# One attention and expert layer: identity behind x, first keys in two pairs of tiles, first turned half of the FFN in two banks

## The chip, the cores and the metric

The kernel runs on the 8 cores of one Trainium2 chip, cores 0 to 3 on one die and 4 to 7 on the other. Every core runs the same program on its own tokens and the cores never talk to each other. The metric is the time of the slowest core, in device microseconds. All times below are microseconds (us) unless they say ns.

## What is computed

One transformer layer: x + attention(layernorm(x)), then x + FFN(layernorm(x)).

```
def _L0_attn_ref(x, ...):                       # x is (4, 1024, 256), 16 heads of 16
    q, k, v = x @ Wq.T + bq, x @ Wk.T + bk, x @ Wv.T + bv
    q = softmax(q, axis=-1)                     # over the 16 channels of a head
    k = softmax(k, axis=-2)                     # over the 1024 tokens
    state = einsum('bhnd,bhne->bhde', k, v)     # 16x16 for each head
    out = einsum('bhnd,bhde->bhne', q, state)
    out = layernorm(out) * ln_g + ln_b
    return out @ Wo.T + bo

def _L0_ffn_ref(x, ...):                        # 16 experts of 128, top 4; one shared FFN of 512
    routed = sum over experts of combine[:, e] * (relu(x @ up_e.T)**2 @ down_e.T)
    return routed + relu(x @ shared_up.T)**2 @ shared_down.T
```

## The kernel before

Each core owns 512 tokens (4 tiles of 128) of one sequence and also reads the 512 others of that sequence, since the softmax of the keys goes over all 1024. Tiles 0 to 3 are its own (half 0), tiles 4 to 7 the others (half 1). `C` is 256 channels, so every product over channels has `KC` = 2 steps of 128 (called k when summed over, c when they are output channels).

Products are done in three passes for accuracy: a value a is split in a_hi (rounded) and a_lo = a - a_hi, and w_hi by a_hi, w_lo by a_hi and w_hi by a_lo are summed. ScalarE (ACT) makes the hi parts, VectorE (DVE) the lo parts of activations, GpSimd (POOL) the lo parts of weights (L1154, L1159).

The program is written out by hand for each engine, in the engine's order, with semaphores. What bears on the change, in the order of the program:

- **Loads.** SyncE (SP) starts the loads one after another: x tiles 0 and 1, tiles 2 and 3, the weights of the keys (raw_k), tiles 4 and 5, tiles 6 and 7, the weights of the queries (raw_q), small tables, then the rest. The 128x128 identity that TensorE (PE) needs for its turns (transposes) is started by ACT on its own queue (L748).
- **Norm of x.** DVE: statistics of two tiles as they land (L874, L836), then `ln_norm` (L856 to L863), a refinement of 1/sqrt with one small instruction for each tile (L856), then the normalised tiles xn (L867); tiles 1 and 7 are normalised by ACT (L661). Order on DVE: tiles 0, 2, 3, statistics of tiles 4 to 7, `x_low(0)`, `ln_norm("x2")`, tiles 4, 5, 6.
- **Warm-up.** PE runs `warm(n, bank)`, n products of ones by ones with no use but to keep it busy (L298), 16, then 3 behind the statistics of tiles 0 and 1, then 5 behind those of tiles 2 and 3.
- **Turn and keys of half 0.** `x_turn(0)` turns tiles 0 to 3 (L305), channels 0 to 127 of all four into one bank of PSUM, then channels 128 to 255 into another. `x_high(0)` (ACT, L667) copies each bank to xT_hi, `x_low(0)` (DVE, L881) makes xT_lo, and `key(0)` makes the keys with 12 products of 512 columns (L315). `query(0)`, `x_turn(1)`, `query(1)` and `key(1)` follow (L344, L305, L315).
- **The middle.** Exponent and sums of the keys, state, attention, output projection.
- **Turn of the FFN's input.** The normalised x1 (tiles `fn`, in the memory of q_tok) is turned in two halves of two tiles: `f_turn(j)` (L458) writes both channel halves into one bank, `f_high(j)` (ACT, L700) makes f_hi of the whole bank, `f_low(j)` (DVE, L981) f_lo. Around it stand `x1_turn` (L481), the router's `gate(j)` (L471) and `up_by_half(j, chunks)`, the first products of the FFN for the first four chunks of 128 hidden units (L509, 6 products of 256 columns for each chunk and half).
- **The FFN.** 20 chunks, `up` and `down`, all 512 tokens at a time (L509, L544, L555), and the output.

## Time and profile before

| what | value |
| --- | --- |
| time, median of 3 runs (lowest to highest) | 109.06 (108.58 to 109.28) |
| the profiled execution's own time | 109.07 |
| its span on the slowest core (core 7); on all cores | 107.3; 106.2 to 107.3 |
| PE busy | 101.7 (95%), 598 matmul passes |
| DVE busy, ACT busy, POOL busy | 78.1, 52.1, 36.7 |
| chain that ended last: PE, DMA, DVE, ACT | 86%, 5%, 3%, 2% |
| clock granted to TensorE | 1.00 in all slices of the page |

The span runs from a core's first instruction to its last. Busy time of PE is not work at its peak, since the warm-up products count too. The chain goes back from the last instruction to whatever released each step, so its lines say which engine set the end.

### The profile page before, as it was taken

To read this page: it belongs to the slowest core of one execution; us is meant where nothing else is said; L and a number is where in the kernel's file an instruction comes from. 1 tells how busy PE (TensorE), PEld (TensorE's weight loads), DVE (VectorE), ACT (ScalarE), POOL (GpSimd) and SP (SyncE) were. 2 spreads that over 40 slices of the span, in tenths; PEclk is the share of its full clock that TensorE was granted. 3 is DMA by queue.
4 is the path that set the end of the run, shared out by engine and by line. 5 is a ranking of instruction groups with operands and counts; after the bars stand their busy time and mean duration, and the time that the engine had idled before them with its cause. 6 is when DMAs were issued, how large, how long until landed. Compare 5 with 4: busy or idle time off the path is not lost.

```text
span 107.3 us, 1746 instructions; the slowest of 8 cores (106.2 to 107.3 us)
## 1 busy us (share of the span) xinstructions
PE 101.7 (95%) x598; PEld 88.4 (82%) x598; DVE 78.1 (73%) x204; ACT 52.1 (49%) x114; POOL 36.7 (34%) x35
## 2 busy tenths in 40 slices
PE   6988899999999999999999999999999999999990
PEld 6985589879999899797988888888888888888880
DVE  0279999897946788962489165996999997777481
ACT  4034728669745347645692864463646532222200
POOL 0001490459696400019200074564477530000000
PEclk9999999999999999999999999999999999999999
DMA  2989999200600700002740038899953600000005
GB/s 62 213 190 287 374 270 309 76 0 0 177 21 0 186 15 0 0 0 47 199 137 14 12 77 187 200 272 270 257 212 116 275 0 0 0 6 0 0 0 196
DMA packets 4360, 12.50 MB, mean 116 GB/s; under 512 B 624, under 2 KB 1136, under 8 KB 3968
## 3 DMA queue, kind: packets, MB, share of 16 engines
q1 hardware_dynamic: 4208, 12.33, 40.7%
q8 instruction: 5, 0.08, 0.3%
q10 hardware_dynamic: 144, 0.07, 0.2%
q14 instruction: 3, 0.02, 0.1%
HBM read 11.83 MB, written 0.56 MB: 115 GB/s over the span
## 4 chain that ended last, share of the span: by engine, by line
PE 86%; DMA 5%; DVE 3%; ACT 2%; issue 1%; SPq 0%; DVEq 0%
PE bank L509 27%; PE bank L544 23%; PE bank L387 7%; PE bank L315 6%; DMA x_tok<-x 5%; PE bank L446 3%; PE bank L344 3%; PE bank L555 3%; PE bank L298 2%; PE bank L434 2%; PE bank L471 1%; PE bank L305 1%; PE bank L379 1%; ACT f_hi L700 1%; PE bank L400 1%; PE bank L426 1%
## 5 line engine op out<-in xcount | busy, mean ns | idle before, releaser
L1159 POOL TENSOR_TENSOR w_lo<-raw_f,w_hi 128x512 fp32r<-128x512 f32 x20 | 25.7, 1295 | 35.5 <-ACT w_hi L689 22.7
L720 ACT ACTIVATE xT_hi<-bank 128x512 fp32r<-128x512 f32 x20 | 12.0, 600 | 21.7 <-DVE bank L1055 21.6
L1062 DVE TENSOR_TENSOR xT_lo<-bank,xT_hi 128x512 fp32r<-128x512 f32 x20 | 13.6, 682 | 3.4 <-ACT xT_hi L720 3.3
L509 PE MATMUL bank<-f_hi,w_hi 128*128 128x512 f32 (+1 forms) x48 | 13.5, 364 | 0.5 <-ACT f_hi L700 0.5
L509 PE MATMUL bank<-f_lo,w_hi 128*128 128x512 f32 (+1 forms) x48 | 13.3, 358 | 0.0
L509 PE MATMUL bank<-f_hi,w_lo 128*128 128x512 f32 (+1 forms) x48 | 13.1, 353 | 0.0
L689 ACT ACTIVATE w_hi<-raw_f 128x512 fp32r<-128x512 f32 x20 | 12.2, 625 | 0.0
L298 PE MATMUL bank<-ones_c 128*128 128x128 f32 x70 | 10.5, 311 | 1.3 <-DVE eps_c L1066 1.1
L1055 DVE SCALAR_TENSOR_TENSOR bank<-bank,e_chan 128x512 f32<-128x512 f32 x16 | 11.2, 699 | 0.5
L298 PEld LDWEIGHTS bank<-ones_c 128*128 128x128 f32 x70 | 9.9, 224 | 1.5 <-DVE eps_c L1066 1.1
L544 PE MATMUL bank<-xT_lo,w_hi 128*128 128x512 f32 x36 | 11.1, 389 | 0.0
L544 PE MATMUL bank<-xT_hi,w_lo 128*128 128x512 f32 x36 | 11.1, 389 | 0.0
L544 PE MATMUL bank<-xT_hi,w_hi 128*128 128x512 f32 x36 | 11.1, 389 | 0.0
L509 PEld LDWEIGHTS bank<-f_hi,w_hi 128*128 128x128 f32 x48 | 8.3, 189 | 2.0 <-ACT f_hi L700 0.9
L509 PEld LDWEIGHTS bank<-f_lo,w_hi 128*128 128x128 f32 x48 | 8.5, 188 | 1.7 <-DVE f_lo L981 0.4
L509 PEld LDWEIGHTS bank<-f_hi,w_lo 128*128 128x128 f32 x48 | 8.5, 188 | 1.3
L1051 DVE SCALAR_TENSOR_TENSOR e_chan<-bank,e_tok 128x512 f32<-128x512 f32 x8 | 5.5, 687 | 3.8 <-PE bank L509 3.8
L387 PE MATMUL bank<-e_tok,xn 128*128 128x128 f32 x64 | 7.7, 277 | 0.2 <-ACT e_tok L678 0.2
L544 PEld LDWEIGHTS bank<-xT_lo,w_hi 128*128 128x128 f32 x36 | 6.8, 188 | 1.4
L544 PEld LDWEIGHTS bank<-xT_hi,w_hi 128*128 128x128 f32 x36 | 6.8, 188 | 1.4
L544 PEld LDWEIGHTS bank<-xT_hi,w_lo 128*128 128x128 f32 x36 | 6.8, 188 | 1.4
L387 PEld LDWEIGHTS bank<-e_tok,xn 128*128 128x128 f32 x64 | 7.4, 192 | 0.5 <-ACT e_tok L678 0.5
(156 smaller groups left out, 174.3 us busy)
## 6 DMA issues: line engine op xcount, KB each, us to landing
raw_f<-weights SPq DMA_DIRECT2D x10, 512.0 KB, 8.3
e_tok<-g_dram SPq DMA_DIRECT2D x2, 1024.0 KB, 6.5
x_tok<-x SPq DMA_DIRECT2D x4, 256.0 KB, 6.1
xn<-g_dram SPq DMA_DIRECT2D x1, 1024.0 KB, 9.8
xn<-g_dram SPq DMA_DIRECT2D x1, 512.0 KB, 7.0
row_c<-rows SPq DMA_DIRECT2D x1, 392.0 KB, 7.7
raw_k<-weights SPq DMA_DIRECT2D x1, 256.0 KB, 6.8
raw_q<-weights SPq DMA_DIRECT2D x1, 256.0 KB, 7.8
```

What stands on the lines that cost most here:

```text
L298: pe.matmul(bank[:, at, 0:P], ones_c[:], ones_c[:], start=True, stop=True)
L315: mm = pe.matmul(bank[:, K_BANK[h][c], :], w[:, at:at + P], a[:, k, h * TOK:(h + 1) * TOK], start=first, stop=last)
L344: mm = pe.matmul(dst, a[:, k, t * P:(t + 1) * P], w[:, w_at + k * C:w_at + (k + 1) * C], start=first and n == 0, stop=n == 3 * KC - 1, ski ...
L387: mm = pe.matmul(bank[:, XE_BANK[c][k], c * P:(c + 1) * P], xn[:, t, k * P:(k + 1) * P], e_tok[:, t, c * P:(c + 1) * P], start=t == 0, sto ...
L509: mm = pe.matmul(bank[:, HID_BANKS[j % len(HID_BANKS)], tokens], w[:, at:at + P], a[:, k, tokens], start=n == 0, stop=n == 3 * KC - 1)
L544: mm = pe.matmul(bank[:, DOWN_BANKS[c], :], w[:, col:col + P], part[:, j % HB, :], start=j == 0 and n == 0, stop=j == CH - LATE - 1 and n ...
L689: a.activation(w_hi[:, f_columns(j)], f_raw(j), ACT.Copy).then_inc(f_w_hi, 1)
L720: a.activation(y_hi[:, j % HB, :], y, ACT.Copy).then_inc(y_hi_done, 1)
L1051: v.scalar_tensor_tensor(out=u[:, j % HB, :], in0=hid, scalar=0.0, in1=g_of(e), op0=ALU.max, op1=ALU.mult).then_inc(weighed, 1)
L1055: v.scalar_tensor_tensor(out=bank[:, Y_BANKS[j % YR], :], in0=hid, scalar=0.0, in1=u[:, j % HB, :], op0=ALU.max, op1=ALU.mult).then_inc(ro ...
L1062: v.tensor_tensor(y_lo[:, j % HB, :], bank[:, Y_BANKS[j % YR], :], y_hi[:, j % HB, :].bitcast(F32), ALU.subtract).then_inc(y_lo_done, 1)
L1159: g.tensor_tensor(w_lo[:, f_columns(j)], f_raw(j), w_hi[:, f_columns(j)].bitcast(F32), ALU.subtract).then_inc(f_w_lo, 1)
```

## The change

Six edits, all in the order or the shape of instructions:

1. The identity is loaded by SP, third in its queue, behind the four own tiles of x; ACT issues no DMA.
2. `x_turn(0)` becomes `x_turn_pair(0)` and `x_turn_pair(1)`: tiles 0 and 1 with both channel halves in one bank, tiles 2 and 3 in the other. `x_high_pair`, `x_low_pair` and `key_pair` follow the pairs, so that the keys of half 0 take 24 products of 256 columns in place of 12 of 512.
3. On ACT the copy of raw_q stands ahead of `ln_root("x2")`, on POOL the work behind the lo parts of the queries' weights waits for DVE's tile 6 (`xn_dve` 6), and on DVE the refinement of four tiles takes two dependent instructions in place of four.
4. The warm-up is 14, 3, 4 in place of 16, 3, 5, and 3 in place of 4 ahead of `f_turn(0)`.
5. `f_turn(0)` writes its channel halves into two banks (4 and 3), and `f_high(0)` and `f_low(0)` work on each by itself, 256 columns at a time.
6. `f_turn(1)` stands ahead of the last chunk of `up_by_half(0, ...)`, so behind two chunks of it and not three.

```
-        FT_BANK = (4, 2)
+        FT_BANK = ((4, 3), (2, 2))
...
             sp.dma_start(x_tok[:, 2:4, :], own[:, 2:4, :]).then_inc(x_in[1], 16)
+            sp.dma_start(ident_c[:], identity).then_inc(ident_in, 16)
             sp.dma_start(raw_k[:], weights[:, 0:PIECE]).then_inc(k_in, 16)
...
+            def x_turn_pair(j):
+                for c in range(KC):
+                    for t in (2 * j, 2 * j + 1):
+                        if c == 0:
+                            pe.wait_ge(*xn_ready(t))
+                        mm = pe.transpose(bank[:, XT_BANK[0][j], c * 2 * P + (t % 2) * P:c * 2 * P + (t % 2 + 1) * P],
+                                          xn[:, t, c * P:(c + 1) * P], ident)
+                mm.then_inc(xT_full, 1)
...
+            def key_pair(j, w, a):
+                pe.wait_ge(xT_lo_done if a is xT_lo else xT_hi_done, j + 1)
+                tokens = slice(j * 2 * P, (j + 1) * 2 * P)
+                for c in range(KC):
+                    for k in range(KC):
+                        at = K_W + k * C + c * P
+                        mm = pe.matmul(bank[:, K_BANK[0][c], tokens], w[:, at:at + P], a[:, k, tokens],
+                                       start=j == 0 and w is w_hi and a is xT_hi and k == 0,
+                                       stop=j == 1 and a is xT_lo and k == KC - 1, skip_group_check=True)
...
-            warm(16, 7)
+            warm(14, 7)
...
-            warm(5, 7)
+            warm(4, 7)
             pe.wait_ge(ident_in, 16)
-            x_turn(0)
-            key(0)
+            x_turn_pair(0)
+            x_turn_pair(1)
+            pe.wait_ge(k_w_hi, 1)
+            for j in range(2):
+                key_pair(j, w_hi, xT_hi)
+            pe.wait_ge(k_w_lo, 1)
+            for j in range(2):
+                key_pair(j, w_lo, xT_hi)
+            for j in range(2):
+                key_pair(j, w_hi, xT_lo)
...
-            warm(4, WARM_BANK)
+            warm(3, WARM_BANK)
             f_turn(0)
             warm(2, WARM_BANK)
             up_by_half(0, range(1))
             gate(0)
-            up_by_half(0, range(1, EARLY))
+            up_by_half(0, range(1, EARLY - 1))
             f_turn(1)
+            up_by_half(0, range(EARLY - 1, EARLY))
...
             def f_high(j):
-                act.wait_ge(fT_full, j + 1)
-                a.activation(f_hi[:, :, j * 2 * P:(j + 1) * 2 * P],
-                             bank[:, FT_BANK[j], :].rearrange("p (k n) -> p k n", k=KC), ACT.Copy).then_inc(fT_hi, 1)
+                if j == 0:
+                    for c in range(KC):
+                        act.wait_ge(fT_full, c + 1)
+                        a.activation(f_hi[:, c, 0:2 * P], bank[:, FT_BANK[0][c], 0:2 * P], ACT.Copy).then_inc(fT_hi, 1)
...
-            act.dma_start(ident_c[:], identity).then_inc(ident_in, 16)
...
-            x_high(0)
-            ln_root("x2")
+            for j in range(2):
+                x_high_pair(j)
             act.wait_ge(q_in, 16)
             a.activation(w_hi[:, Q_W:Q_W + PIECE], raw_q[:], ACT.Copy).then_inc(q_w_hi, 1)
+            ln_root("x2")
...
+                if hi - lo > 2:
+                    then(v.tensor_tensor(r[:, 2], r[:, 1], r[:, 1], ALU.mult))
+                    last = v.tensor_tensor(r[:, 2], r[:, 2], r[:, 3], ALU.mult)
...
+            pool.wait_ge(xn_dve, 6)
```

The instructions move as follows. First PE at the turn and the keys of half 0, before; bank is PSUM, and what stands in brackets are the semaphores that the first instruction of a row waits for:

```order
L305 MATMUL bank<-ident_c,xn 128x128 [waits xn_dve,ident_in]
L305 MATMUL bank<-ident_c,xn 128x128 [waits xn_act]
L305 MATMUL bank<-ident_c,xn 128x128 [waits xn_dve] x2
L305 MATMUL bank<-ident_c,xn 128x128 x4
L315 MATMUL bank<-xT_hi,w_hi 128x512 [waits xT_hi_done,k_w_hi]
L315 MATMUL bank<-xT_hi,w_hi 128x512 [waits xT_hi_done] x3
L315 MATMUL bank<-xT_hi,w_lo 128x512 [waits xT_hi_done,k_w_lo]
```

And the same place after:

```order
L307 MATMUL bank<-ident_c,xn 128x128 [waits xn_dve,ident_in]
L307 MATMUL bank<-ident_c,xn 128x128 [waits xn_act]
L307 MATMUL bank<-ident_c,xn 128x128 x2
L307 MATMUL bank<-ident_c,xn 128x128 [waits xn_dve] x2
L307 MATMUL bank<-ident_c,xn 128x128 x2
L327 MATMUL bank<-xT_hi,w_hi 128x256 [waits xT_hi_done,k_w_hi]
L327 MATMUL bank<-xT_hi,w_hi 128x256 x3
L327 MATMUL bank<-xT_hi,w_hi 128x256 [waits xT_hi_done]
L327 MATMUL bank<-xT_hi,w_hi 128x256 x3
L327 MATMUL bank<-xT_hi,w_lo 128x256 [waits xT_hi_done,k_w_lo]
```

Only two turns stand behind tile 3's first one, where four did, and the first four products need tiles 0 and 1 alone. Next ACT from its start to the turn of half 1, before:

```order
L748 DMA ident_c<-identity 128x128
L749 ACT_TABLE_LOAD
L636 ACTIVATE root<-mv,eps_c 128x2 [waits var_ready,ones_set]
...
L667 ACTIVATE xT_hi<-bank 128x512 [waits xT_full] x2
L636 ACTIVATE root<-mv,eps_c 128x4 [waits var_ready]
L638 ACTIVATE root<-root 128x4 [waits log_ready]
L760 ACTIVATE w_hi<-raw_q 128x512 [waits q_in]
L661 ACTIVATE xn<-x_tok,root 128x256 [waits norm_ready]
```

And after:

```order
L785 ACT_TABLE_LOAD
L662 ACTIVATE root<-mv,eps_c 128x2 [waits var_ready,ones_set]
...
L692 ACTIVATE xT_hi<-bank 128x2x256 [waits xT_full] x2
L796 ACTIVATE w_hi<-raw_q 128x512 [waits q_in]
L662 ACTIVATE root<-mv,eps_c 128x4 [waits var_ready]
L664 ACTIVATE root<-root 128x4 [waits log_ready]
L687 ACTIVATE xn<-x_tok,root 128x256 [waits norm_ready]
```

The two copies to xT_hi keep their size, the copy of raw_q moved ahead of the root of tiles 4 to 7. Last PE at the FFN's second turn, behind the third chunk's first half, before:

```order
L509 MATMUL bank<-f_lo,w_hi 128x256 [waits fT_lo]
L509 MATMUL bank<-f_lo,w_hi 128x256
L509 MATMUL bank<-f_hi,w_hi 128x256 [waits f_w_lo,f_w_hi]
L509 MATMUL bank<-f_hi,w_hi 128x256
L509 MATMUL bank<-f_hi,w_lo 128x256 x2
L509 MATMUL bank<-f_lo,w_hi 128x256 [waits fT_lo]
L509 MATMUL bank<-f_lo,w_hi 128x256
L458 MATMUL bank<-ident_c,q_tok 128x128 [waits fn_dve]
L458 MATMUL bank<-ident_c,q_tok 128x128 [waits fn_act]
L458 MATMUL bank<-ident_c,q_tok 128x128 x2
L481 MATMUL bank<-ident_c,x_tok 128x128 [waits x1_done]
```

And after:

```order
L525 MATMUL bank<-f_lo,w_hi 128x256 [waits fT_lo]
L525 MATMUL bank<-f_lo,w_hi 128x256
L472 MATMUL bank<-ident_c,q_tok 128x128 [waits fn_dve]
L472 MATMUL bank<-ident_c,q_tok 128x128 [waits fn_act]
L472 MATMUL bank<-ident_c,q_tok 128x128 x2
L525 MATMUL bank<-f_hi,w_hi 128x256 [waits fT_hi,f_w_lo,f_w_hi]
L525 MATMUL bank<-f_hi,w_hi 128x256 [waits fT_hi]
L525 MATMUL bank<-f_hi,w_lo 128x256 x2
L525 MATMUL bank<-f_lo,w_hi 128x256 [waits fT_lo]
L525 MATMUL bank<-f_lo,w_hi 128x256
L495 MATMUL bank<-ident_c,x_tok 128x128 [waits x1_done]
```

The turn of the second half moved ahead of the six products of the fourth chunk.

## Rows read from the trace of the kernel before

**Rows 1.** Span and mean granted clock of the fastest core.

```profile
core 4: 106.2 us, clock 1.000
```

**Rows 2.** DMA of core 7, 0 to 8 us: a queue, and an issue with its us to landing.

```profile
q10 hardware_dynamic: 144, 0.07, 2.8%
...
raw_q<-weights SPq DMA_DIRECT2D x1, 256.0 KB, 7.8
```

**Rows 3.** Timeline of PE, core 7, first half: start us, us, what, idle before.

```profile
8.88 0.55 PE L305 MATMUL bank<-ident_c,xn 128*128 128x128 f32 x2
9.87 1.09 PE L305 MATMUL bank<-ident_c,xn 128*128 128x128 f32 x6 [0.45 <-DVE xn L867]
11.30 1.36 PE L315 MATMUL bank<-xT_hi,w_hi 128*128 128x512 f32 x4 [0.34 <-ACT xT_hi L667]
12.50 1.09 PE L315 MATMUL bank<-xT_hi,w_lo 128*128 128x512 f32 x4
...
14.46 0.47 PE L344 MATMUL bank<-w_hi,xT_hi 128*128 128x256 f32 x2
...
15.97 1.04 PE L305 MATMUL bank<-ident_c,xn 128*128 128x128 f32 x8
```

**Rows 4.** Timeline of ACT, core 7, first half.

```profile
10.56 1.09 ACT L667 ACTIVATE xT_hi<-bank 128x512 fp32r<-128x512 f32 x2 [0.99 <-PE bank L305]
...
12.34 0.62 ACT L760 ACTIVATE w_hi<-raw_q 128x512 fp32r<-128x512 f32 x1
...
21.08 0.69 ACT L673 ACTIVATE e_chan<-bank,k_top 128x512 f32<-128x512 f32 x1 [0.92 <-DVE k_top L892]
```

**Rows 5.** Timeline of DVE, core 7, the same stretch.

```profile
6.41 0.75 DVE L874 BATCH_NORM_STATS2 stats<-x_tok 128x6 f32<-128x256 f32 x2 [0.46 <-DMA x_tok<-x]
...
11.98 1.28 DVE L881 TENSOR_TENSOR xT_lo<-bank,xT_hi 128x512 fp32r<-128x512 f32 x2
13.18 0.81 DVE L856 TENSOR_SCALAR root<-root 128x1 f32<-128x1 f32 x4
...
14.60 1.20 DVE L867 TENSOR_SCALAR xn<-x_tok,mv,root 128x256 f32<-128x256 f32 x3
```

**Rows 6.** Timeline of POOL, core 7, the same stretch.

```profile
13.03 1.28 POOL L1154 TENSOR_TENSOR w_lo<-raw_q,w_hi 128x512 fp32r<-128x512 f32 x1 [1.55 <-ACT w_hi L760]
```

**Rows 7.** Timeline of PE, core 7, the FFN's turns.

```profile
43.13 0.61 PE L458 MATMUL bank<-ident_c,q_tok 128*128 128x128 f32 x4
...
44.43 0.50 PE L509 MATMUL bank<-f_hi,w_hi 128*128 128x256 f32 x2 [0.24 <-ACT f_hi L700]
...
45.15 0.50 PE L509 MATMUL bank<-f_lo,w_hi 128*128 128x256 f32 x2
...
48.54 0.60 PE L458 MATMUL bank<-ident_c,q_tok 128*128 128x128 f32 x4
...
49.82 0.50 PE L509 MATMUL bank<-f_hi,w_hi 128*128 128x256 f32 x2 [0.25 <-ACT f_hi L700]
...
50.55 0.51 PE L509 MATMUL bank<-f_lo,w_hi 128*128 128x256 f32 x2
```

**Rows 8.** Timeline of ACT, core 7, the same stretch.

```profile
47.53 0.60 ACT L695 ACTIVATE q_tok<-x_tok,root 128x256 f32<-128x256 f32 x1 [0.92 <-DVE root L863]
49.17 0.60 ACT L700 ACTIVATE f_hi<-bank 128x512 fp32r<-128x512 f32 x1 [1.04 <-PE bank L458]
```

**Rows 9.** Timeline of DVE, core 7, the same stretch.

```profile
43.43 0.88 DVE L961 SCALAR_TENSOR_TENSOR x_tok<-bank,root,x_tok 128x256 f32<-128x256 f32 x2
44.41 0.69 DVE L981 TENSOR_TENSOR f_lo<-bank,f_hi 128x512 fp32r<-128x512 f32 x1
```

**Rows 10.** Timeline of DVE, core 7: two operations of 256 columns that read a bank.

```profile
24.44 0.74 DVE L916 TENSOR_TENSOR o_gain<-o_gain,bank 128x256 f32<-128x256 f32 x2
```

**Rows 11.** Timeline of ACT, core 4: a load that came late.

```profile
19.05 0.63 ACT L689 ACTIVATE w_hi<-raw_f 128x512 fp32r<-128x512 f32 x1 [0.62 <-DMA raw_f<-weights]
```

**Rows 12.** Busy time by stretch, core 7 (PE, PEld, DVE, ACT, POOL, then granted clock, DMA).

```profile
106.00:107.00 1.00, 0.00 (x0) 0.00 (x0) 0.00 (x0) 0.00 (x0) 0.00 (x0) 0.98 0.35 118
```

More of the change, by code:

```diff
@@ L318, in key_pass, with key @@
                     mm.then_inc(k_full, 1)
-            def key(h):
-                pe.wait_ge(k_w_hi, 1)
-                if h == 0:
-                    for c in range(KC):
-                        key_pass(h, c, w_hi, xT_hi)
-                    pe.wait_ge(k_w_lo, 1)
-                    for c in range(KC):
-                        key_pass(h, c, w_lo, xT_hi)
-                    for c in range(KC):
-                        key_pass(h, c, w_hi, xT_lo)
-                else:
-                    for c in range(KC):
-                        key_pass(h, c, w_hi, xT_hi)
-                        key_pass(h, c, w_lo, xT_hi)
-                        key_pass(h, c, w_hi, xT_lo)
+            def key():
+                for c in range(KC):
+                    key_pass(c, w_hi, xT_hi)
+                    key_pass(c, w_lo, xT_hi)
+                    key_pass(c, w_hi, xT_lo)
             def tokens_by_weights(dst, a_hi, a_lo, t, w_at, first, lo_ready=None):
@@ L514, in up_by_half @@
             def up_by_half(h, chunks):
-                pe.wait_ge(fT_hi, h + 1)
+                if h == 1:
+                    pe.wait_ge(fT_hi, KC + 1)
                 for j in chunks:
@@ L571, in _ @@
             query(1)
-            key(1)
+            key()
             prepare_wo()
@@ L698, in f_high @@
             def f_high(j):
-                act.wait_ge(fT_full, j + 1)
-                a.activation(f_hi[:, :, j * 2 * P:(j + 1) * 2 * P],
-                             bank[:, FT_BANK[j], :].rearrange("p (k n) -> p k n", k=KC), ACT.Copy).then_inc(fT_hi, 1)
+                if j == 0:
+                    for c in range(KC):
+                        act.wait_ge(fT_full, c + 1)
+                        a.activation(f_hi[:, c, 0:2 * P], bank[:, FT_BANK[0][c], 0:2 * P], ACT.Copy).then_inc(fT_hi, 1)
+                else:
+                    act.wait_ge(fT_full, KC + 1)
+                    a.activation(f_hi[:, :, 2 * P:4 * P], bank[:, FT_BANK[1][0], :].rearrange("p (k n) -> p k n", k=KC),
+                                 ACT.Copy).then_inc(fT_hi, 1)
             def relu(j):
@@ L853, in ln_norm @@
                 r = root[:, :, lo:hi]
-                for n in range(hi - lo):
-                    one = slice(n, n + 1)
-                    last = v.tensor_scalar(r[:, 2, one], r[:, 1, one], r[:, 1, one], r[:, 3, one], ALU.mult, ALU.mult)
+                if hi - lo > 2:
+                    then(v.tensor_tensor(r[:, 2], r[:, 1], r[:, 1], ALU.mult))
+                    last = v.tensor_tensor(r[:, 2], r[:, 2], r[:, 3], ALU.mult)
+                else:
+                    for n in range(hi - lo):
+                        one = slice(n, n + 1)
+                        last = v.tensor_scalar(r[:, 2, one], r[:, 1, one], r[:, 1, one], r[:, 3, one], ALU.mult,
+                                               ALU.mult)
                 then(last)
@@ L979, in f_low @@
                 at = slice(j * 2 * P, (j + 1) * 2 * P)
-                dve.wait_ge(fT_hi, j + 1)
-                v.tensor_tensor(f_lo[:, :, at], bank[:, FT_BANK[j], :].rearrange("p (k n) -> p k n", k=KC),
-                                f_hi[:, :, at].bitcast(F32), ALU.subtract).then_inc(fT_lo, 1)
+                dve.wait_ge(fT_hi, KC + j)
+                if j == 0:
+                    for c in range(KC):
+                        last = v.tensor_tensor(f_lo[:, c, at], bank[:, FT_BANK[0][c], 0:2 * P],
+                                               f_hi[:, c, at].bitcast(F32), ALU.subtract)
+                else:
+                    last = v.tensor_tensor(f_lo[:, :, at], bank[:, FT_BANK[1][0], :].rearrange("p (k n) -> p k n", k=KC),
+                                           f_hi[:, :, at].bitcast(F32), ALU.subtract)
+                last.then_inc(fT_lo, 1)
             def route_scores():
@@ L1079, in _ @@
             ln_var("x2")
-            x_low(0)
+            for j in range(2):
+                x_low_pair(j)
             ln_norm("x2")
```

35 lines of the change are left out of this document (25 added, 10 removed).

## The prediction, made before the changed kernel ran

> **What bounds the kernel now.** I read the chain that ended last first: 86% of it is PE, and from the first product of the FFN on PE's timeline shows no idle time up to its last product. So the FFN's chunks cannot be shortened by moving things, and what counts is only how early PE gets there and how much it idles on the way. Two places are left. The first is the start: until 11.30 PE waits for a chain of loading, statistics, norm, turn and copy. The timeline of PE shows 0.45 of idle time ahead of tile 2 and 0.34 ahead of the first key product, both put down to DVE or ACT [rows 3]. The second is the turn of the FFN's input, where PE idles 0.24 and 0.25 for f_hi and then again a little for f_lo [rows 7]. The cores differ only by the start: core 4 spans 106.2 [rows 1] and core 7 107.3, and it is the landing of tiles 2 and 3 that differs. On core 7 DVE idles 0.46 for them, to 6.41 [rows 5]. All other work moves with PE, so a shift at one of these places should reach the end. The profiled execution took 109.07 with a span of 107.3, 1.77 around it, and stands at the median (109.06). The sum is made on core 7 and against 109.07.
>
> **Part 1, the identity behind x.** Today its 144 packets run on their own queue q10 while x is still coming. They take 2.8% of 16 engines' time over 8 us [rows 2], which is 0.028 x 8 = 0.22 on each engine. All of it has passed before tiles 2 and 3 land. Behind x it no longer stands in their way, and DVE can use up to its 0.46 of idle time [rows 5]. So the gain is between 0 (the slowest engine of the 16 is late for another reason) and 0.46; I take 0.20, next to the packets' own time. What it may cost: every later issue of SP comes one issue later, but the bytes ahead of raw_k, of tiles 4 to 7 and of raw_q are the same. raw_q was issued at about 3.1 and landed 7.8 later, at 10.9 [rows 2]; its copy moves from 12.34 to about 11.4, so it stays in time. The identity itself is wanted at 8.88 [rows 3], over 2 us behind the landing of x.
>
> The row shows a queue of its own that took its share while SP's queue was full. The Trainium skill (DMA: Bandwidth & Descriptors, "Queues, rings and completion order" and "Issuing engines are not separate DMA queues") says that each DMA engine takes turns between queues by packet and that a second issuing engine saves only issue time. By that rule the identity's packets delay x's one for one, and the sum would take the whole 0.22; nothing else here hangs on it.
>
> **Part 2, the keys in pairs.** Tile 3's first turn starts when DVE has its xn, about 10.19 (the second of the six in the row from 9.87 [rows 3]; each takes 0.33 behind a wait, and ACT starts at 10.56 [rows 4] when it is through). In the new order two more turns of tiles 2 and 3 stand between it and ACT, 0.17 and 0.11 apart by that row, so x_high_pair(1) starts at about 10.79 in place of 10.56, a loss of 0.23. But it is then the only copy that is left. Tiles 0 and 1 are turned at 8.88 to 9.6 and copied from about 9.7 to 10.3, so their four products run from 10.6 to 11.1 while PE waits for the second copy. From a copy's start to the first product it is 0.74 (10.56 to 11.30 [rows 3, 4]), or 0.65 where f_hi was waited for; so the second pair's four products start at 11.44 to 11.53 and take 0.58 (0.34 for the first two behind a wait and 0.24 for the next, as at 44.43 [rows 7]). The hi pass ends at 12.02 to 12.11 where it ended at 12.50: 0.39 to 0.48 sooner, because the old one waited for two copies with 512 columns each behind them. The other 16 products of 256 columns cost 0.12 each, as the twelve from 14.46 to 15.97 (0.126 with their start) [rows 3], so 1.92 to 2.0, against 1.96 for eight of 512. The keys end at about 13.98 in place of 14.46. I take **0.48**, bounds 0.30 and 0.55.
>
> What could take it back is what is late next. xT_lo: DVE makes it at 11.98, in order behind the statistics of tiles 4 to 7, until 13.26 [rows 5]; the second pair's lo products come at about 13.5, so there is 0.2 to spare. The queries' w_lo: POOL had it at 14.31 [rows 6], which would bind at 13.98. That is what moving the copy of raw_q ahead of ln_root pays for: the copy at 11.4, POOL until about 13.3. ln_root("x2") stands behind that copy now and would start at 11.95 in place of 11.90; DVE wants the root at 13.18 only. xn of tiles 4 to 6 ended at 15.80 [rows 5] and x_turn(1) comes at 15.97 - 0.48 = 15.49, so without an edit tile 6 would be late by 0.3. Four small instructions in 0.81 [rows 5] become two in about 0.40 (a quarter of the 0.81 each), which puts xn of tile 6 at 15.39, just in time; POOL's o_bias moves out of this stretch, which can only help. The new wait on POOL holds o_bias, bv_heads and the lo part of chunk 0; they start about 0.8 later than 14.30 and end near 17, while PE wants o_bias at 20.5 and chunk 0's lo part waited for ACT until 19.1 anyway. So these edits cost nothing and earn nothing by themselves.
>
> **Part 3, the warm-up.** Two products fewer at the start and one fewer ahead of the turn are four and two passes of 0.11. Ahead of x_turn PE stood ready at 8.88 and tile 0 was ready at 8.73, so one fewer gives 0.1 there, of which nothing is left at tile 2 (9.87, a wait for DVE). Zero.
>
> **Part 4, the first turned half.** f_turn(0) runs at 43.13 [rows 7], and stays there since it follows the norm. Its first bank is full 0.2 earlier, and with copies of 256 columns f_hi would be complete at about 44.2 in place of 44.38, its first part at 43.9. PE's first four products can run 0.4 earlier. But the next two want f_lo, and DVE is busy with residual(1) until 44.31 [rows 9]: f_low(0) can start at about 44.25 to 44.33 and its two operations take 0.74 [rows 10] in place of 0.69 from 44.41 [rows 9]. f_lo is ready at 45.0 to 45.07 against 45.10. So the two banks move the products at 45.15 [rows 7] by **0.05** (0 to 0.1), and PE waits for DVE where it waited for ACT.
>
> **Part 5, f_turn(1) sooner.** Before, f_turn(1) and x1_turn(1) were the only work over the copy at 49.17 to 49.77 [rows 8], and PE idled to 49.82; f_lo held it until 50.55 again, where two pairs of 0.34 and 0.24 would have been through at 50.40 [rows 7]. Now the fourth chunk (0.80 behind turns) lies over the copy too. PE comes to the turn 0.72 earlier, at 47.8, but ACT's fn of tile 3 ends at 48.13 [rows 8], held by DVE's chain behind f_low(0), so the turn ends near 48.5 less part 4's 0.05. Then 0.80 for the chunk and 0.43 for x1_turn: PE starts the second half's first chunk at 49.65, f_hi is there at 49.3 and f_lo at 50.0 (wanted at 50.2), so nothing waits. The lo products come at about 50.2 where they came at 50.55. The places together give **0.40**, bounds 0.2 and 0.5.
>
> **Sum.** 0.20 + 0.48 + 0.40 = 1.08, so 109.07 - 1.08 = 107.99; I say **108.0**. That a measurement can tell it from no change takes about 1%, and this is just that.
>
> **Rivals.** First, the identity does nothing for the slowest core and the turn gives its lower bound: 109.07 - 0.40 - 0.20 = 108.5. For it: tiles 2 and 3 need not be late because of 64 KB. Against it: 0.22 of every engine's time.
>
> Second, a load becomes the bound. On core 4 ACT waited 0.62 for the third raw_f chunk at 19.05 [rows 11], and the keys' exponent stands behind that copy. If such landings do not move, a core whose start was late reaches 19.05 to 19.5 sooner and waits there. Core 7 has 0.92 of idle time on ACT ahead of the first exponent [rows 4], so it would lose 0.1 to 0.3 of the start's 0.68: 108.2.
>
> Third, more than summed: tiles 2 and 3 gain the full 0.46 and the others their upper bounds, 109.07 - 0.46 - 0.55 - 0.50 = 107.56.
>
> Fourth, slower: the shorter warm-up costs the clock. PE would idle four passes longer ahead of tiles 2 and 3's statistics, about 0.7. If the granted clock fell from 2.4 to 1.2 GHz there, the keys and queries from 11.3 to 16 would take twice as long, up to 3 or 4 more, and the kernel would end at 110 to 111. It decides if the fall comes within such a gap. Against it, the clock stood at 1.00 through gaps of 0.45, and fell only late in 106.00 to 107.00 [rows 12], over 2 us behind PE's last product. The Trainium skill (TensorE: Matmul & The Clock Gate, "What's actually happening") says that the clock falls back after a stretch of idleness; the row agrees that such a fall exists. I give it 0.04.
>
> **How the numbers follow.** Forecast 108.0, within 0.2 of it: 0.42. Rival one 0.24, rival two 0.12, rival three 0.13, slower 0.04, and 0.05 for a loss that I do not see. 1% below 109.06 is 107.97: half of the forecast, a bit less, and rival three lie under it, so faster 0.46. Slower by over 1% 0.05, the rest 0.49. The range goes from the third rival less a little, 107.4, to above the first with the spread of single runs, 108.8.
>
> **What the changed profile would show.** DVE's statistics of tiles 2 and 3 with no or less idle time ahead; the first query product 0.5 to 0.7 before 14.46; POOL's w_lo of the queries through before it; no PE idle time ahead of x_turn(1); in the FFN's turn a wait of PE for f_lo near 44.5, one for fn ahead of f_turn(1), and none for f_hi ahead of the second half. Wrong would be an idle PE ahead of the first query (POOL or DVE late), exponents of the keys behind raw_f, or a granted clock below 1 in the first 16 us.

## The result and the profile after

The changed kernel took 107.53 (median of 4 runs, 107.33 to 107.67) where the kernel before took 108.97 (median of 4 runs on the same chip, 108.58 to 109.28): a ratio of 0.9869, 95% interval 0.983 to 0.9907, so 1.44 us or 1.3% faster. The profiled execution took 107.66. From its page, the busy times, the granted clock and the chain that ended last:

```profile
PE 100.3 (95%) x602; PEld 88.1 (83%) x602; DVE 77.1 (73%) x203; ACT 52.4 (49%) x115; POOL 36.5 (34%) x35
...
PEclk9999999999999999999999999999999999999999
...
PE 82%; DVE 6%; DMA 5%; ACT 3%; issue 1%; SPq 0%; DVEq 0%
```

And span and mean clock of its slowest and its fastest core; before, the slowest was core 7 with 107.3 and the fastest core 4 with 106.2 [rows 1]:

```profile
core 2: 105.9 us, clock 1.000
core 4: 104.4 us, clock 1.000
```

PE still sets the end, with 82% of the chain where it had 86%. The timeline of PE on core 2, first half, which answers to [rows 3]:

```profile
1.06 5.47 PE L299 MATMUL bank<-ones_c 128*128 128x128 f32 x34 [1.06 <-DVE eps_c L1120]
7.26 1.16 PE L299 MATMUL bank<-ones_c 128*128 128x128 f32 x8 [0.73 <-DVE mv L873]
8.65 0.77 PE L307 MATMUL bank<-ident_c,xn 128*128 128x128 f32 x4 [0.23 <-DVE xn L909]
9.64 0.87 PE L307 MATMUL bank<-ident_c,xn 128*128 128x128 f32 x4 [0.22 <-DVE xn L909]
10.26 0.71 PE L327 MATMUL bank<-xT_hi,w_hi 128*128 128x256 f32 x4
11.19 0.74 PE L327 MATMUL bank<-xT_hi,w_hi 128*128 128x256 f32 x4 [0.22 <-ACT xT_hi L692]
11.77 1.12 PE L327 MATMUL bank<-xT_hi,w_lo 128*128 128x256 f32 x8
...
13.69 0.40 PE L357 MATMUL bank<-w_hi,xT_hi 128*128 128x256 f32 x2
...
15.13 1.04 PE L316 MATMUL bank<-ident_c,xn 128*128 128x128 f32 x8
```

Products of tiles 0 and 1 run at 10.26 while tiles 2 and 3 are still being copied. The hi pass ends at 11.77 (before: 12.50), the queries start at 13.69, and no idle time stands ahead of the turn of half 1 at 15.13. The small instructions that refine the root are two now, in front of xn of tiles 4 to 6 at 13.60. DVE on the same core, against [rows 5]:

```profile
3.35 0.75 DVE L916 BATCH_NORM_STATS2 stats<-x_tok 128x6 f32<-128x256 f32 x2 [2.30 <-DMA x_tok<-x]
...
6.17 0.75 DVE L916 BATCH_NORM_STATS2 stats<-x_tok 128x6 f32<-128x256 f32 x2 [1.58 <-DMA x_tok<-x]
...
11.74 1.28 DVE L922 TENSOR_TENSOR xT_lo<-bank,xT_hi 128x512 fp32r<-128x512 f32 x2
12.94 0.15 DVE L892 TENSOR_TENSOR root<-root 128x4 f32<-128x4 f32 x1
...
13.60 1.05 DVE L909 TENSOR_SCALAR xn<-x_tok,mv,root 128x256 f32<-128x256 f32 x3
```

Tiles 0 and 1 are there at 3.35, and DVE then idles 1.58 for tiles 2 and 3. On core 7 of the kernel before the first two tiles came 1.36 later and the second two 0.24 later, so that only 0.46 of idle time stood between:

```profile
4.71 0.75 DVE L874 BATCH_NORM_STATS2 stats<-x_tok 128x6 f32<-128x256 f32 x2 [3.66 <-DMA x_tok<-x]
```

POOL there, against [rows 6]; ACT gave it the copy of raw_q from 11.04 to 11.66, where it was 12.34 to 12.96 [rows 4]:

```profile
11.73 1.30 POOL L1209 TENSOR_TENSOR w_lo<-raw_q,w_hi 128x512 fp32r<-128x512 f32 x1 [0.47 <-ACT w_hi L796]
```

The FFN's turns on PE, against [rows 7]:

```profile
40.97 0.60 PE L495 MATMUL bank<-ident_c,x_tok 128*128 128x128 f32 x4
42.07 0.84 PE L472 MATMUL bank<-ident_c,q_tok 128*128 128x128 f32 x4
...
44.23 0.51 PE L525 MATMUL bank<-f_lo,w_hi 128*128 128x256 f32 x2 [0.17 <-DVE f_lo L1031]
...
46.95 0.86 PE L472 MATMUL bank<-ident_c,q_tok 128*128 128x128 f32 x4
47.56 0.48 PE L525 MATMUL bank<-f_hi,w_hi 128*128 128x256 f32 x2
...
48.70 0.48 PE L525 MATMUL bank<-f_hi,w_hi 128*128 128x256 f32 x2
...
49.56 0.29 PE L485 MATMUL bank<-gate_parts,f_hi 128*128 128x32 f32 x2
```

The idle times for f_hi are gone, and one of 0.17 for f_lo has come. The same two marks on core 7 of the kernel before, the turn of x1 and the second router product:

```profile
41.80 0.60 PE L481 MATMUL bank<-ident_c,x_tok 128*128 128x128 f32 x4
50.90 0.29 PE L471 MATMUL bank<-gate_parts,f_hi 128*128 128x32 f32 x2
```

The span of the slowest core fell by 1.40 (107.3 to 105.9), and it can be cut at these marks:

| stretch, slowest core of each | before | after | gain | predicted |
| --- | --- | --- | --- | --- |
| start to the statistics of tiles 2 and 3 | 6.41 | 6.17 | 0.24 | 0.20 |
| from there to the first query product | 8.05 | 7.52 | 0.53 | 0.48 |
| from there to the turn of x1 | 27.34 | 27.28 | 0.06 | - |
| turn of x1 to the second router product | 9.10 | 8.59 | 0.51 | 0.40 |
| from there to the end | 56.4 | 56.34 | 0.06 | - |

Two waits are new, each on one other core. On core 3 tiles 4 and 5 landed late, and xT_lo stands behind their statistics on DVE; on core 5 raw_q was late. PE of core 3, then of core 5:

```profile
12.06 1.34 PE L327 MATMUL bank<-xT_lo,w_hi 128*128 128x256 f32 x8 [0.62 <-DVE xT_lo L922]
```

```profile
13.38 0.48 PE L357 MATMUL bank<-w_hi,xT_hi 128*128 128x256 f32 x2 [0.35 <-POOL w_lo L1209]
```

### The profile page after: what moved, and what is told of

Read it like the earlier page. It is cut to its first block, busy times and chain, and to the rows that moved or that the text cites. A ratio compares the mean times of both kernels' runs of the same rounds, so it can differ in the third digit from the quotient of the medians.

```text
span 105.9 us, 1754 instructions; the slowest of 8 cores (104.4 to 105.9 us)
## 1 busy us (share of the span) xinstructions
PE 100.3 (95%) x602; PEld 88.1 (83%) x602; DVE 77.1 (73%) x203; ACT 52.4 (49%) x115; POOL 36.5 (34%) x35
## 2 busy tenths in 40 slices
DMA packets 4360, 12.50 MB, mean 118 GB/s; under 512 B 624, under 2 KB 1136, under 8 KB 3968
## 4 chain that ended last, share of the span: by engine, by line
PE 82%; DVE 6%; DMA 5%; ACT 3%; issue 1%; SPq 0%; DVEq 0%
PE bank L525 26%; PE bank L561 23%; PE bank L400 7%; DMA x_tok<-x 5%; PE bank L357 3%; PE bank L572 3%; PE bank L339 3%; PE bank L327 3%; PE bank L447 2%; PE bank L459 2%; DVE root L897 2%; PE bank L485 2%; PE bank L392 1%; PE bank L413 1%; PE bank L439 1%; ACT xe L675 1%
## 5 line engine op out<-in xcount | busy, mean ns | idle before, releaser
L299 PE MATMUL bank<-ones_c 128*128 128x128 f32 x62 | 9.4, 310 | 1.8 <-DVE eps_c L1120 1.1
L299 PEld LDWEIGHTS bank<-ones_c 128*128 128x128 f32 x62 | 8.7, 223 | 2.0 <-DVE eps_c L1120 1.1
```

The lines of the kernel that those rows point to most:

```text
L299: pe.matmul(bank[:, at, 0:P], ones_c[:], ones_c[:], start=True, stop=True)
```

## The experiments

Each ratio is to the kernel before in runs on the same chip, with its 95% interval. Kernels of one group share these runs (before: 109.25 in the first group, 108.92 in the second, 109.27 in the third).

**First group: which part is worth what.**

**Identity alone.**

```
             sp.dma_start(x_tok[:, 2:4, :], own[:, 2:4, :]).then_inc(x_in[1], 16)
+            sp.dma_start(ident_c[:], identity).then_inc(ident_in, 16)
...
-            act.dma_start(ident_c[:], identity).then_inc(ident_in, 16)
```

> The kernel before with one edit: the identity is loaded by SP behind the four own tiles of x. Theory A (identity costs x its own packets, 0.22 us on each DMA engine): DVE starts the statistics of tiles 2 and 3 about 0.2 us sooner on the mean of the eight cores (5.80 before), time 0.2 us below before, ratio 0.998. Theory B (a second queue costs x more than its packets, as the changed kernel's mean of 5.14 hints): the mean is about 5.15 and the time is 0.4 to 0.7 us below before, ratio 0.994 to 0.996. If the difference between the two profiles was luck: 5.8 and ratio 1.000.

Measured: 108.79, ratio 0.9961 (0.9928 to 0.9994), which holds theory A's 0.998 as well as theory B's 0.994 to 0.996. The spans of the eight cores lie between 106.2 and 106.7, closer together than before (106.2 to 107.3). PE of core 0, where the statistics of tiles 2 and 3 start at 4.85:

```profile
1.06 8.52 PE L299 MATMUL bank<-ones_c 128*128 128x128 f32 x48 [1.06 <-DVE eps_c L1066]
9.41 1.04 PE L306 MATMUL bank<-ident_c,xn 128*128 128x128 f32 x8
```

All 48 warm-up passes run without a gap until 9.4, and the turns only then. Over the eight cores the statistics of tiles 2 and 3 start at 4.89 on the mean against 5.80 before, 0.91 sooner, but the first query product at 13.63 against 13.90, 0.27 sooner. The warm-up kept the rest: on six of the eight cores the first key product stands 1.38 behind a first turn that came straight behind the warm-up, and on the other two DVE's path is the longer one. (These two profiles stand at the two ends of their kind; over more of them the statistics move by 0.46, see the third group.) The warm-up does not end at one time either: the passes come 7 in 1 us at first and 10 to 12 in 1 us later, and the pace changes at about 4 on core 4 of this kernel and at about 7 on core 0.

**Keys in pairs alone** (edits 2 and 3 and the start of edit 4).

```
-            x_turn(0)
-            key(0)
+            x_turn_pair(0)
+            x_turn_pair(1)
...
```

> The start of the changed kernel without its identity move and with the FFN's turns as before: keys in pairs, raw_q sooner, two instructions of norm, POOL's wait, shorter warm-up. Theory A: 0.5 us below before (ratio 0.9955), the first query product 7.5 us behind the start of the statistics of tiles 2 and 3 where it was 8.05. Rival: the start is held by the landings of x and of tiles 4 to 7, so less than 0.2 us reaches the end.

Measured: 108.83, ratio 0.9955 (0.9918 to 0.9993). The first query product comes 7.51 to 7.83 behind the statistics of tiles 2 and 3, as theory A had it. On seven cores the span is 105.3 to 106.6. Core 5 took 107.7, with this row, which no core of the kernel before shows:

```profile
23.16 1.33 PE L391 MATMUL bank<-ident_c,e_chan 128*128 128x128 f32 x8 [0.89 <-ACT e_chan L699]
```

The keys' exponent stood behind a late chunk of raw_f on ACT. This is the prediction's second rival, on one core of one execution.

**FFN edits alone** (edits 5 and 6, and 3 warm-up products ahead of `f_turn(0)`).

```
-        FT_BANK = (4, 2)
+        FT_BANK = ((4, 3), (2, 2))
...
-            up_by_half(0, range(1, EARLY))
+            up_by_half(0, range(1, EARLY - 1))
             f_turn(1)
+            up_by_half(0, range(EARLY - 1, EARLY))
```

> The kernel before with the FFN's part alone: first turned half in two banks, one warm-up product fewer ahead of it, second turn one half chunk sooner. Theory A: 0.40 us below before as predicted. Rival (from the changed profile, where the stretch from x1_turn to the gate of the second half is 0.51 us shorter): 0.5 us, ratio 0.9953.

Measured: 108.53, ratio 0.9952 (0.9924 to 0.9979). From the turn of x1 to the second router product it is 8.58 to 8.62 on all eight cores, so the rival's 0.5 and not the predicted 0.40. The three parts alone give 0.39%, 0.45% and 0.48%, together 1.32%, and the whole change gave 1.31%. The parts add up as far as this can tell: each has an interval of about 0.3% to either side, so that the sums are this close is partly luck.

**The changed kernel with the identity on ACT's queue.**

```
-            sp.dma_start(ident_c[:], identity).then_inc(ident_in, 16)
...
+            act.dma_start(ident_c[:], identity).then_inc(ident_in, 16)
```

> The changed kernel with the identity back on ACT's queue, all else as changed. If the parts add and the identity is worth what its packets take: 0.2 us above the changed kernel, so about 107.8 or ratio 0.989. If the identity is worth 0.6 us: 108.1, ratio 0.992, with the mean start of the statistics of tiles 2 and 3 back at about 5.8.

Measured: 107.98, ratio 0.9897 (0.9855 to 0.9939): 0.28% above the changed kernel, with intervals that overlap, and between the two theories. Its profiled execution took 109.58, with tiles 2 and 3 at 7.0 and 8.0 on two cores, so only its time is used.

**Second group: inside the FFN's turn, and the helping edits.**

**Two banks alone** (with 3 warm-up products ahead of the turn).

```
-        FT_BANK = (4, 2)
+        FT_BANK = ((4, 3), (2, 2))
...
```

> The kernel before with the first turned half in two banks and one warm-up product fewer ahead of it; the second turn where it was. As predicted (part 4): 0.05 to 0.1 us below before, ratio 0.999 to 1.000, the idle time of PE for f_hi ahead of the first chunk turned into idle time for f_lo. Rival: f_hi was the bound, then 0.2 us or more, ratio 0.998.

Measured: 108.84, ratio 0.9972 (0.9937 to 1.0007), which the time cannot tell from nothing. The trace can. PE of core 0, whose turn of x1 started at 40.94:

```profile
44.20 0.51 PE L512 MATMUL bank<-f_lo,w_hi 128*128 128x256 f32 x2 [0.17 <-DVE f_lo L992]
...
48.87 0.50 PE L512 MATMUL bank<-f_hi,w_hi 128*128 128x256 f32 x2 [0.25 <-ACT f_hi L709]
...
49.94 0.29 PE L472 MATMUL bank<-gate_parts,f_hi 128*128 128x32 f32 x2
```

From 40.94 to 49.94 it is 9.00, against 9.10 before: 0.10 for the two banks, and PE waits 0.17 for DVE where it waited 0.24 for ACT.

**The second turn sooner, alone.**

```
-            up_by_half(0, range(1, EARLY))
+            up_by_half(0, range(1, EARLY - 1))
             f_turn(1)
+            up_by_half(0, range(EARLY - 1, EARLY))
```

> The kernel before with the second turn one chunk of a half sooner and one bank for each half as before. As predicted (part 5): 0.35 us below before, ratio 0.997, no idle time of PE ahead of the second half's first chunk. Rival: the turn waits so long for ACT's fn of tile 3 that under 0.2 us is left.

Measured: 108.4, ratio 0.996 (0.9925 to 0.9995). PE of core 0, whose turn of x1 started at 40.86:

```profile
43.49 0.50 PE L509 MATMUL bank<-f_hi,w_hi 128*128 128x256 f32 x2 [0.24 <-ACT f_hi L701]
...
48.69 0.49 PE L509 MATMUL bank<-f_hi,w_hi 128*128 128x256 f32 x2
...
49.54 0.29 PE L471 MATMUL bank<-gate_parts,f_hi 128*128 128x32 f32 x2
```

The first wait stays and the second is gone; 49.54 - 40.86 = 8.68, 0.42 less than before. With the two banks' 0.10 that is 0.52, and the changed kernel shows 0.51.

**The changed kernel without edit 3.**

```
+            ln_root("x2")
             act.wait_ge(q_in, 16)
             a.activation(w_hi[:, Q_W:Q_W + PIECE], raw_q[:], ACT.Copy).then_inc(q_w_hi, 1)
-            ln_root("x2")
...
-            pool.wait_ge(xn_dve, 6)
```

> The changed kernel without edit 3: the copy of raw_q behind the root of tiles 4 to 7, the refinement in four instructions, no new wait of POOL. As predicted (they are cover, worth nothing alone): PE idles about 0.3 us ahead of the first query for POOL's lo part of the weights (ready at 14.3 on the old scale, wanted at 14.0), and tile 6 comes about 0.3 late for the turn of half 1; the two overlap, so 0.3 to 0.5 us above the changed kernel, ratio to before about 0.991. Rival: they are idle decoration, same time as the changed kernel, 0.987.

Measured: 108.04, ratio 0.9894 (0.983 to 0.9958), 0.25% above the changed kernel, with intervals that overlap. Every core shows the wait, 0.32 to 0.41; PE of core 2:

```profile
13.09 0.47 PE L357 MATMUL bank<-w_hi,xT_hi 128*128 128x256 f32 x2 [0.38 <-POOL w_lo L1209]
```

The first query product comes at 13.47 on the mean of the cores against 12.93 in the changed kernel. What shows is the copy of raw_q and POOL's work behind it; of the two small DVE instructions and of POOL's new wait no trace shows a share, since the three were not run apart.

**The changed kernel with a warm-up of 12, 3 and 2 products.**

```
-            warm(14, 7)
+            warm(12, 7)
...
-            warm(4, 7)
+            warm(2, 7)
```

> The changed kernel with a warm-up of 12, 3, 2 in place of 14, 3, 4. Theory A (the prediction's part 3): the warm-up hides in the wait for x on the slowest core, so no change, ratio to before 0.987. Theory B (from the identity alone: with x landing sooner the warm-up, which ended at 8.9 us while tile 0 was ready at 7.1, held PE on most cores): the first turn starts at once with tile 0 on every core, fast cores gain 0.4 to 0.9 us at the first turn and 0.1 to 0.3 us at the first key product, the median core gains 0.1 to 0.3 us, the slowest nearly nothing when it is one with late tiles. Theory C: the clock is not granted in time and the first products run at half speed, 0.5 us or more slower.

Measured: 107.67, ratio 0.9837 (0.9764 to 0.9909). This is not told apart from the changed kernel by its time. Over 5 executions no core shows a granted clock below 0.99. Seven cores span 104.6 to 105.3, and core 3 takes 106.7, because raw_q was late:

```profile
14.44 0.48 PE L357 MATMUL bank<-w_hi,xT_hi 128*128 128x256 f32 x2 [1.09 <-POOL w_lo L1209]
```

In this execution (108.47, the longest of the five) the late load set the slowest core's time. Without the core where raw_q was late the first query comes at 12.69 on the mean, against 12.86 in the changed kernel: 0.17, as theory B had it for the median core.

**Third group: the queue and the warm-up, by themselves.**

**The changed kernel with the identity first in SP's queue.**

```
+            sp.dma_start(ident_c[:], identity).then_inc(ident_in, 16)
             sp.dma_start(x_tok[:, 0:2, :], own[:, 0:2, :]).then_inc(x_in[0], 16)
             sp.dma_start(x_tok[:, 2:4, :], own[:, 2:4, :]).then_inc(x_in[1], 16)
-            sp.dma_start(ident_c[:], identity).then_inc(ident_in, 16)
```

> The changed kernel with the identity first in SP's queue, ahead of all of x in place of behind the own tiles. Theory A (the identity's bytes cost x's landing, because they move ahead of it or beside it): tiles 0 and 1 land 0.2 to 0.5 later than in the changed kernel, where their statistics start at 3.66 on the mean of the cores, and tiles 2 and 3 (5.14 there) about as much later; since the warm-up now waits behind these statistics, all of it reaches the end: about 0.3, a time near 107.9. Rival B (only the second queue costs, the bytes themselves nothing): tiles 2 and 3 stay within 0.1 of 5.14 and the time within 0.1 of the changed kernel's.

Measured: 109.08, ratio 0.9988 (0.996 to 1.0016). The whole gain is gone, four times what theory A expected. DVE of core 2:

```profile
4.16 0.75 DVE L916 BATCH_NORM_STATS2 stats<-x_tok 128x6 f32<-128x256 f32 x2 [3.11 <-DMA x_tok<-x]
...
7.45 0.75 DVE L916 BATCH_NORM_STATS2 stats<-x_tok 128x6 f32<-128x256 f32 x2 [2.06 <-DMA x_tok<-x]
```

Means over the eight cores of each profile. The start of the statistics is not the landing: those of tiles 2 and 3 cannot start sooner than about 1.15 behind those of tiles 0 and 1, and on most cores it is this that holds them.

| identity | statistics of tiles 0 and 1 | statistics of tiles 2 and 3 | tiles 0 and 1, issue to landing | tiles 2 and 3, issue to landing |
| --- | --- | --- | --- | --- |
| on ACT's queue (5 kernels) | 4.23 | 5.55 | 3.47 | 4.01 |
| behind x on SP (7 kernels) | 3.68 | 5.09 | 2.92 | 3.76 |
| first on SP (1 kernel) | 4.85 | 7.05 | 3.66 | 5.10 |

With the identity behind x instead of on ACT's queue, tiles 0 and 1 land 0.55 sooner and tiles 2 and 3 only 0.25. DVE waited for tiles 2 and 3 on 8 cores of 40 in the first row and on 19 of 56 in the second. (The sixth kernel with the identity on ACT's queue, the one whose profiled execution took 109.58, is left out of these means.) With the identity first, x is issued 0.47 later, the step between two issues of SP, and the identity's packets were 0.22 of each engine's time; against the second row tiles 0 and 1 land 1.2 later and tiles 2 and 3 1.8.

**The changed kernel with the old warm-up of 16, 3 and 5.**

```
-            warm(14, 7)
+            warm(16, 7)
...
-            warm(4, 7)
+            warm(5, 7)
```

> The changed kernel with the old warm-up at the start, 16, 3 and 5 products in place of 14, 3 and 4. Theory A (x lands earlier than PE is through with the long warm-up, so the shorter one is what lets the earlier landing reach the end): PE comes to the first turn 0.2 to 0.35 later on the cores where x was early, and the time is 0.2 to 0.3 above the changed kernel's, 107.75. Rival B, as the prediction had it (the warm-up is worth zero): PE waits for tile 2 or for the copy anyway, and the time stays within 0.1 of 107.5.

Measured: 107.98, ratio 0.9896 (0.9849 to 0.9943), 0.27% above the changed kernel, as theory A had it, with intervals that overlap. The trace tells more. The first turn comes at 8.98 on the mean of the cores against 7.95, 1.03 later where theory A had 0.2 to 0.35. PE of core 2, where the statistics of tiles 2 and 3 start at 4.78:

```profile
1.06 8.26 PE L299 MATMUL bank<-ones_c 128*128 128x128 f32 x48 [1.06 <-DVE eps_c L1120]
...
13.48 0.40 PE L357 MATMUL bank<-w_hi,xT_hi 128*128 128x256 f32 x2
```

From the statistics to the first query it is 8.70 here and 7.51 to 7.53 on six cores of the changed kernel. On the two cores where these statistics start last, at 5.84, it is 7.83 and 7.85. So with the old warm-up this early core loses 1.18 of its lead (part of that is the pace of its passes), a late one loses 0.3, and the mean of the first query moves by 0.50 (13.43 against 12.93).

**The kernel before with the identity on SP and a warm-up of 12, 3 and 2.**

```
-            warm(16, 7)
+            warm(12, 7)
...
-            warm(5, 7)
+            warm(2, 7)
```

> The kernel before with two edits: the identity on SP behind the own tiles of x, and a warm-up of 12, 3 and 2 products. With the identity alone the ratio was 0.9961, 0.43 less. Theory A (the old warm-up held the earlier landing back): the first turn starts 0.4 to 0.6 earlier than with the identity alone and the time is 108.3 to 108.5, a ratio of 0.992 to 0.994. Rival B (the warm-up is worth zero): a ratio of 0.996 as with the identity alone. A third way: the shorter warm-up costs the clock, to be seen as a granted clock below 1 in the first 16 us and a time of 110 or more.

Measured: 110.04, ratio 1.0061 (1.0029 to 1.0094): slower than the kernel before. The third way is what came, though not on every core. Seven cores of the profile do gain: their first turn comes at 7.56 on the mean and their first query at 13.23, 1.37 and 0.40 before the identity alone (theory A had 0.4 to 0.6 for the turn), and they span 105.9 to 106.3. Core 5 spans 108.1 at a mean clock of 0.984. Its stretches (PE, PEld, DVE, ACT, POOL, then granted clock, DMA):

```profile
2.00:3.00 1.00, 1.00 (x7) 1.00 (x6) 0.00 (x0) 0.02 (x1) 0.00 (x0) 1.00 0.88 317
...
5.00:6.00 1.00, 1.00 (x11) 0.95 (x9) 0.42 (x2) 0.50 (x2) 0.00 (x0) 1.00 0.84 174
6.00:7.00 1.00, 0.30 (x3) 0.16 (x2) 0.93 (x6) 0.18 (x1) 0.00 (x0) 1.00 0.89 231
...
10.00:11.00 1.00, 0.66 (x4) 0.25 (x2) 0.96 (x6) 0.99 (x2) 0.83 (x1) 1.00 0.68 110
11.00:12.00 1.00, 1.00 (x3) 0.83 (x3) 0.97 (x7) 0.71 (x3) 0.00 (x0) 0.50 0.57 97
...
14.00:15.00 1.00, 1.00 (x4) 0.77 (x4) 0.98 (x4) 0.60 (x1) 0.00 (x0) 0.80 0.96 253
```

And PE there:

```profile
6.84 0.71 PE L299 MATMUL bank<-ones_c 128*128 128x128 f32 x4 [0.70 <-DVE mv L836]
8.23 0.55 PE L306 MATMUL bank<-ident_c,xn 128*128 128x128 f32 x2 [0.68 <-DVE xn L867]
9.22 1.09 PE L306 MATMUL bank<-ident_c,xn 128*128 128x128 f32 x6 [0.44 <-DVE xn L867]
10.65 2.04 PE L316 MATMUL bank<-xT_hi,w_hi 128*128 128x512 f32 x4 [0.34 <-ACT xT_hi L668]
```

Behind four idle times of 0.34 to 0.70 the granted clock falls to 0.50, the level of 1.2 GHz, in the keys, and stays there from about 11 to 14.4. The first query comes 9.48 after the statistics, where cores at full clock take 8.07: 1.41 lost. It is the prediction's fourth rival. The Trainium skill (TensorE: Matmul & The Clock Gate, "What's actually happening") says that the throttled clock is the default and that only activity releases it; the trace agrees, 0.50 behind the idle stretch and 1.00 again later.

Idle time alone does not settle it. The core of this profile with the next most of it up to the keys, core 3 with 0.29, 0.44 and 0.34, kept 1.00. But so did core 1 of the changed kernel with the identity first, whose PE idled 2.02 at one place and 0.23, 0.23 and 0.21 behind it, 2.69 in all against the 2.16 here:

```profile
8.70 1.16 PE L299 MATMUL bank<-ones_c 128*128 128x128 f32 x8 [2.02 <-DVE mv L873]
```

So what has to come together for the fall is not shown.

In 9 of the 12 executions at least one core was at a mean clock below 0.99, 10 cores of 96 in all. In two of the other three the slowest core spanned 108.4 and 108.7 at 0.997 and 0.995, and in one of the nine it was a core of 108.5 at 0.996 and not the one with the lower clock; for these there is no trace. So the fall of the clock is shown for most of the loss and not for all.

**The changed kernel with the warm-up of 12, 3 and 2, and xT_lo of tiles 0 and 1 ahead of the statistics of tiles 4 to 7.**

```
+            x_low_pair(0)
             x_stats("x2")
             ln_var("x2")
-            for j in range(2):
-                x_low_pair(j)
+            x_low_pair(1)
```

> The changed kernel with the shorter warm-up of 12, 3 and 2 products, and with DVE's xT_lo of tiles 0 and 1 ahead of the statistics of tiles 4 to 7. It stands against the same kernel with the shorter warm-up alone (107.67). If the wait of DVE for tiles 4 and 5 behind which xT_lo stands costs the slowest core, the wait goes and it gains 0.1 to 0.3: 107.4 to 107.6, with no idle time of PE for xT_lo on any core. The rival: the statistics come 0.65 later, the normalised tiles 4 to 6 with them, and PE waits for them ahead of the turn of half 1: 0.3 slower, about 108.0.

Measured: 108.46, ratio 0.9935 (0.9906 to 0.9964), some 1% above the same kernel without the second edit, with intervals that just touch. Both theories had the place wrong. PE of core 2:

```profile
12.94 0.74 PE L327 MATMUL bank<-xT_lo,w_hi 128*128 128x256 f32 x4 [1.08 <-DVE xT_lo L922]
```

Tiles 0 and 1 have their xT_lo in time, but DVE waits for its copy with the statistics undone, which then stand ahead of the xT_lo of tiles 2 and 3. PE waits 0.34 to 1.27 for that on seven cores; on the eighth, where raw_q was late, it waits 0.35 for POOL's w_lo in its place.

## Why the prediction was right or wrong

**Direction and order of size were right.** 108.0 was forecast, 107.53 came, inside the range of 107.4 to 108.8 but not within the forecast's own 0.2. Of the 0.47, 0.10 is the kernel before, which took 108.97 here and not 109.07; the rest is a gain of 1.44 for 1.08. All terms were on the low side: 0.24 for 0.20, 0.53 for 0.48, 0.51 for 0.40 (just above its bound of 0.5), and 0.12 in the two stretches that had no term. That the time lies next to the third rival's 107.56 is partly luck: of the upper bounds which that rival adds up, the keys and the turn came near theirs, and the identity's 0.46 did not come on the slowest core.

**Part 1, the identity: the size was near, the place was only half of it.** The step "0.028 x 8 = 0.22 on each engine", set against the landing of tiles 2 and 3, holds: they land 0.25 sooner on the mean with the identity behind x. The Trainium skill (DMA: Bandwidth & Descriptors, "Issuing engines are not separate DMA queues") says that loads of all issuing engines interleave on the same DMA engines; the trace agrees for tiles 2 and 3, 0.25 for 0.22. What the prediction had nothing for is that tiles 0 and 1 land 0.55 sooner, over twice the packets' time, and that DVE, through with them sooner, starts the statistics of tiles 2 and 3 0.46 sooner on the mean. The sign "no or less idle time ahead" of these statistics was therefore wrong on the slowest core: 1.58 where it had been 0.46. The 0.24 measured on the slowest cores compares core 7 of one execution with core 2 of another, so its nearness to 0.20 is partly luck. By the time, the identity alone gives 0.39% of 109.25, 0.43, with an interval of 0.07 to 0.79 that the term of 0.20 lies in. With the identity ahead of x the delay is 1.8, of which only 0.69 is one issue and its packets.

**Part 2, the keys in pairs: the chain was right, the cover better than forecast.** The copy of the second pair starts at 10.54, which is 10.78 on the clock of core 7 with its 0.24, for 10.79 forecast. The hi pass ends at 12.01 on that clock, for 12.02 to 12.11; the queries start at 13.93, for 13.98. The new order needs POOL's w_lo sooner than the old one had it, as described, and without edit 3 PE waits 0.38. One step missed, at no cost: xn of tile 6 was forecast at 15.39, "just in time", and ends at 14.65, 14.89 on core 7's clock. The two small instructions take 0.38, for 0.40; but from them to xn it is 0.28 where it was 0.58, and the three xn take 1.05 where they took 1.20.

**Part 3, the warm-up: "Zero" is the step that failed.** It looked at core 7 alone, where DVE was late with tile 2 anyway. Once x lands sooner, the warm-up is what PE is busy with while tiles 0 and 1 stand ready: with the identity alone 0.64 of 0.91 was lost to it, and in the changed kernel the old warm-up puts the first query 0.50 later on the mean of the cores. It also priced a warm-up pass at 0.11, the pace of later passes; from 2 to 3 us there are 7 of them in 1 us, 0.14 each. The traces give the three products 0.3 on a core with a late x; by the time, 0.27%, they are not safely told from nothing.

**Part 4, two banks: right.** 0.10 for 0.05, the upper bound of 0 to 0.1, and the wait moved from ACT to DVE as said.

**Part 5, the second turn sooner: the mechanism was right, the size 0.07 to 0.11 short.** PE does wait for fn inside the turn (0.61 from 46.95 to the next row where four turns in a row take 0.43), and nothing waits ahead of the second half. The four turns of x1 take 0.35 there, the old row's 0.43 was counted; that is 0.08 of it.

**The loads: right on the slowest core and too sure.** raw_q "stays in time" held there, but it was late by 0.35 on core 5 of the changed kernel and by 1.09 on one core with the shorter warm-up. raw_f was late by 0.89 and 0.85 on one core of two other profiles, and in both that core was the slowest. The second rival exists; in the changed kernel's profile it was not on the slowest core.

**The fourth rival** did not come in the changed kernel, but it exists as described: a cut warm-up, idle times ahead of the turn, and the keys at the lower clock. Its price of up to 3 or 4 was too high, 1.41 on the core that shows it; that the 110.04 of that kernel lies in its 110 to 111 is luck, since it is another kernel, with the keys and the FFN's turn as they were. The changed kernel has a warm-up shorter by three products and not seven, and the pairs shorten the gaps behind it (0.22 and 0.22 where 0.44 and 0.34 stood): with the same short warm-up and the pairs no core of 40 was below 0.99, or 1 of 96 where xT_lo was also moved, against 10 of 96 without the pairs. That the shorter gaps are what keeps the clock fits these counts, but is not shown by itself.

**Left open:** why 64 KB delays tiles 0 and 1 from another queue by 0.55 and all of x from ahead of it by far more than its packets' time, what else than idle time it takes for the clock to fall, and how often a late load is on the slowest core, since each kernel has one profile.

## What to carry to other kernels

When a load is made to land sooner, look at what the engine behind it does meanwhile: a warm-up that was free becomes the bound, and must be cut with the load. When it is cut, look at the gaps behind it and at the clock of every core in several executions: here a shorter warm-up with the old gaps cost the clock for some 3 us, on some cores and in some executions only. An edit that moves work ahead of its old place on one engine (the copy of raw_q) can be what another edit needs, here a wait of 0.3 to 0.4 in the trace that it takes away; and work put ahead on an engine that must then wait for its input holds back all that stands behind it.
